# Silu on ScalarE for all experts, the routing exponential as a power on Pool, the last two hidden products in PSUM

## The chip, the cores and the metric

One Trainium2 chip, eight cores. Each core runs the same program on its own 4 of the 32 sequences; the weights are the same on all, and no core talks to another. The metric is the time of one execution on the device, in microseconds, of the slowest core. A profile shows one execution; its times count from the first instruction of the core shown.

In this text TensorE is PE in the profile, VectorE is DVE, ScalarE is ACT, Pool is POOL (GpSimd) and the queue that starts most transfers is SP.

## The reference

A cross-attention layer and a gated mixture-of-experts layer, both added to their input:

```python
x = x + tanh(g_xattn) * xattn(layernorm(x), ctx)       # 8 heads of 64, softmax over 256 columns
x = x + tanh(g_ffn) * ffn(layernorm(x))

# ffn, on 2048 tokens of 256, 256 tokens a core
scores = softmax(xf @ gate_w.T)                         # 8 routed experts
weights, idx = top_k(scores, 2)
h = einsum('td,eid->eti', xf, w1)
g = silu(h) * einsum('td,eid->eti', xf, w3)             # 128 hidden units an expert
eo = einsum('eti,edi->etd', g, w2)
y = sum over the experts of eo * (weight if the expert is one of the token's two, else 0)
z = silu(xf @ ws1.T) * (xf @ ws3.T) @ ws2.T             # one shared expert
```

## The kernel before, in words

The order of work on each of the five engines is written out by hand; semaphores order the engines among themselves. An engine runs its own list strictly in order, so an instruction that waits holds up all that are behind it.

**Precision.** A large product is made of three matmuls: each operand is split into a high part (fp32r, a copy with rounding made by ScalarE) and a low part (the operand minus its high part, made by VectorE or Pool); high by high, low by high and high by low are summed in PSUM.

**Stages.** The first 57 us are attention, in eight half-sequences (`TURNS`), with the splitting of the nine experts' weights (w_raw into w_hi and w_lo) put between. Then come the tokens: 256 a core in two groups of 128, t = 0 and 1 (`PAIRS`). Their layer norm uses a power with exponent -0.5 on Pool for one over the root (L1203, L1245). The rest is the expert stage; expert 0 is the shared one and 1 to 8 are routed, and all nine are computed for all tokens.

**Expert stage.** Experts 0 to 3 (`EARLY`) are computed with tokens as rows (`hidden_by_tokens`), so their hidden product has to be turned by TensorE (`turn_hidden`, L635); experts 4 to 8 have the hidden units as rows from the start (`first`, L647 to L650). The gate and up products h and u of an expert share one PSUM bank, except the last expert's, of which the up product lies in another bank. Per expert: ScalarE computes t = tanh(h / 2) (`tanh_half`, L881). VectorE computes hs = (t + 1) * h (`hidden_gate`, L1098), which is twice silu(h), and g = hs * u (`hidden_up`, L1108), in SBUF. ScalarE copies g to its high part gh (`hidden_high`, L887). The low part gl = g - gh is made on VectorE for experts 0 to 3 out of the turned product in PSUM (`hidden_low_early`, L1113), on Pool for 4 to 6 (L1291) and on VectorE for 7 and 8 (`hidden_low_late`, L1127). TensorE multiplies with w2 (`second`, L731 to L733). For token group 0 VectorE adds the result times the token's combine weight to x1 (`add_expert`, L1119); for group 1 ScalarE scales it (`result_out`, L895) and Pool adds it (L1297), except expert 8, whose group 1 VectorE adds as well, after Pool's eighth addition. The output transfers (L397) follow the last addition of each group.

**What binds the order.** g has three buffers (`G_BUFS`), hs two. There are four banks for gate and up products, so `first(4)` can start only when gl(0) has been read out of its bank, `first(5)` when gl(1) has. `SECONDS_AFTER`, `SPLIT_AFTER` and `ADDED_AFTER` give which second products, splits and additions follow which expert. TensorE's order near the change is: expert 0 of group 1, the logits, expert 1, expert 2, turning of g(0), expert 3, turning of g(1), `first(4)`, `second(0)`, turning of g(2), `first(5)` and so on.

**Routing.** VectorE copies the logits of both groups (128 x 16) to SBUF and takes the top of each token; `ties` and `beats` (128 x 128) compare each expert's logit with each other's; `ties` is multiplied with a constant triangle, one instruction a group (L1146), and added to `beats` (L1151), whose sum over a row is the expert's rank (L1156). `left` is the logit minus the top; ScalarE takes its exponential (L902); VectorE sums it, takes the reciprocal, scales, and keeps those of rank 0 and 1 in `comb` (L1154 to L1166). Since hs is twice silu, the second gate's tanh is halved once (`hgf`, L1086, in the attention stage) and stands in all combine weights. In VectorE's list these steps are mixed with the gate and up steps of experts 0 to 2.

Of the kernel before, what the change touches and what calls it, by code (L numbers as in the profile page):

```python
# [14 lines left out]
P = 128  # L15
# [7 lines left out]
TOK = B * C  # L23
# [99 lines left out]
def build(nc, wqk, wvo, small, xc, xres, w_all, out):  # L123
    with ExitStack() as stack:
# [20 lines left out]
        hgf = sb("hgf", [P, 1])  # L145
# [50 lines left out]
        th = [sb(f"th{q}", [P, TOK]) for q in range(2)]  # L196
# [16 lines left out]
        def up_of(e):  # L213

            return phu[(e + (e == EXPERTS - 1)) % len(phu)][:, TOK:2 * TOK]

# [86 lines left out]
        rexp_done = sem("rexp_done")  # L303
        hu_filled = sem("hu_filled")
        gate_filled = sem("gate_filled")
        th_done = sem("th_done")
        hs_done = sem("hs_done")
# [444 lines left out]
        def _(act):  # L752
# [117 lines left out]
            for e in range(HALVES - 1, EXPERTS):  # L870
                weights_high(e)
            act.wait_ge(bnt_done, PAIRS)
# [4 lines left out]
            def tanh_half(e):  # L877
                act.wait_ge(*((hu_filled, e + 1) if e < EXPERTS - 1 else (gate_filled, 1)))

                need(act, hs_done, e - 1)  # L880
                act.activation(by_pairs(th[e % 2][:, :]), gate_and_up(e)[0], ACT.Tanh, scale=0.5).then_inc(th_done, 1)  # L881

            def hidden_high(e):
# [3 lines left out]
                act.activation(gh[e % G_BUFS][:, :], phu[e][:, 0:TOK] if e < EARLY else g[e % G_BUFS][:, :], ACT.Copy).then_inc(ghi_done, 1)  # L887
# [9 lines left out]
            for e in range(EARLY):  # L897
                tanh_half(e)
                if e == LAG:
                    hidden_high(0)  # L900
                    act.wait_ge(left_done, 1)
                    act.activation(score[:, :, :], left[:, :, :], ACT.Exp).then_inc(rexp_done, 1)  # L902
            hidden_high(1)
            for e in range(EARLY, EXPERTS - 1):
                tanh_half(e)
# [6 lines left out]
            tanh_half(EXPERTS - 1)  # L912
# [6 lines left out]
        def _(dve):  # L919
# [134 lines left out]
            for n in TURNS:  # L1054
# [28 lines left out]
                if n == 4:  # L1083
                    dve.wait_ge(tanh_done, 1)
                    dve.tensor_tensor(tgb[:, :], tg[:, 0:1], kst[:, K_BO:K_BO + 1], ALU.mult).then_inc(tg_done, 1)  # L1085
                    dve.tensor_scalar(hgf[:, :], tg[:, 1:2], 0.5, None, ALU.mult).then_inc(tg_done, 1)  # L1086

                    dve.wait_ge(tg_done, 2)
                    dve.tensor_copy(comb[:, :, 0], hgf[:, :].broadcast_to([P, PAIRS])).then_inc(tg_done, 1)
# [6 lines left out]
            def hidden_gate(e):  # L1096
                dve.wait_ge(th_done, e + 1)
                dve.scalar_tensor_tensor(out=by_pairs(hs[e % 2][:, :]), in0=by_pairs(th[e % 2][:, :]), scalar=1.0, in1=gate_and_up(e)[0],  # L1098
                                         op0=ALU.add, op1=ALU.mult).then_inc(hs_done, 1)

            def hidden_up(e):
                dve.wait_ge(hs_done, e + 1)
# [248 lines left out]
```

## Time and profile before

| | |
|---|---|
| median of 3 runs | 86.92 us (86.79 to 89.5) |
| the profiled execution | 86.77 us, span 85.0 us on its slowest core (core 3; the eight cores 83.9 to 85.0) |
| TensorE matmuls busy | 79.3 us, 93% of the span, 1166 instructions |
| VectorE busy | 61.3 us, 72%, 146 instructions |
| ScalarE busy | 50.4 us, 59%, 89 instructions |
| Pool busy | 48.4 us, 57%, 69 instructions |
| ScalarE tanh of the experts | 9 instructions, 382 ns each |
| VectorE hs of the experts | 9 instructions, 411 ns each |
| last VectorE addition | from 82.34, 0.48 us |

The span is the time from the first to the last instruction of one core in one execution; the execution's own time is a little longer. A busy share is a mean over stages, so the table says which engine is full, not what a stage waits for. In the timelines an instruction's start and length are given; neighbours on one engine overlap by up to 0.1 us, as one starts while the last one's results are written. What stands in brackets is the idle time of the engine ahead of the instruction and which instruction of another engine ended it. A power on Pool is the operation `pow` of two tensors.

### The profile page before, as it was taken

To read this page: it belongs to the slowest core of one execution; us is meant where nothing else is said; L and a number is where in the kernel's file an instruction comes from. 1 tells how busy PE (TensorE), PEld (TensorE's weight loads), DVE (VectorE), ACT (ScalarE), POOL (GpSimd) and SP (SyncE) were. 2 spreads that over 40 slices of the span, in tenths; PEclk is the share of its full clock that TensorE was granted. 3 is DMA by queue.
4 is the path that set the end of the run, shared out by engine and by line. 5 is a ranking of instruction groups with operands and counts; after the bars stand their busy time and mean duration, and the time that the engine had idled before them with its cause. 6 is when DMAs were issued, how large, how long until landed. Compare 5 with 4: busy or idle time off the path is not lost.

```text
span 85.0 us, 2863 instructions; the slowest of 8 cores (83.9 to 85.0 us)
## 1 busy us (share of the span) xinstructions
PE 79.3 (93%) x1166; PEld 68.5 (81%) x1166; DVE 61.3 (72%) x146; ACT 50.4 (59%) x89; POOL 48.4 (57%) x69
## 2 busy tenths in 40 slices
PE   5999999999999999999999999999999899999940
PEld 3555677987799999899888887799899699999830
DVE  4043978788889779788998559665528997858980
ACT  2324479768696596883988837393154544638610
POOL 7233506963038999896998953808380003666760
PEclk9999999999999999999999999999999999999999
DMA  0708826075452463352300000000000000000003
GB/s 13 212 28 257 179 102 184 9 187 149 165 169 44 165 174 72 136 193 71 118 8 0 4 8 0 0 0 8 0 0 0 0 8 0 0 0 0 0 0 123
DMA packets 2892, 5.92 MB, mean 70 GB/s; under 512 B 320, under 2 KB 1216, under 8 KB 2880
## 3 DMA queue, kind: packets, MB, share of 16 engines
q1 hardware_dynamic: 2592, 5.48, 22.1%
q10 hardware_dynamic: 288, 0.26, 1.2%
q8 instruction: 9, 0.15, 0.7%
q14 instruction: 3, 0.02, 0.1%
HBM read 5.48 MB, written 0.26 MB: 68 GB/s over the span
## 4 chain that ended last, share of the span: by engine, by line
PE 71%; DVE 15%; ACT 5%; issue 4%; POOL 1%; ACTq 0%; DVEq 0%; POOLq 0%
PE pa_banks L570 16%; PE ring_banks L532 11%; PE ring_banks L404 6%; PE ring_banks L498 5%; DVE nmax L957 3%; PE ring_banks L473 3%; PE ring_banks L548 3%; PE ring_banks L461 3%; PE ring_banks L506 3%; PE ring_banks L647 3%; PE ring_banks L648 2%; PE ring_banks L650 2%; DVE x L1119 2%; DVE tgb L1085 2%; PE ring_banks L451 2%
## 5 line engine op out<-in xcount | busy, mean ns | idle before, releaser
L957 DVE TENSOR_REDUCE nmax<-ring_banks 128x4 fp32r<-128x1024 f32 x15 | 18.3, 1223 | 5.4 <-PE ring_banks L498 5.2
L796 ACT ACTIVATE ex<-ring_banks 128x1024 f32<-128x1024 f32 x16 | 16.2, 1026 | 5.3 <-PE ring_banks L548 5.2
L1217 POOL TENSOR_TENSOR w_lo<-w_raw,w_hi 128x768 fp32r<-128x768 f32 x9 | 16.5, 1837 | 4.1 <-ACT w_hi L812 2.4
L570 PEld LDWEIGHTS pa_banks<-u,ex 128*64 128x64 f32 x480 | 14.8, 138 | 2.0 <-ACT ex L796 0.8
L570 PE MATMUL pa_banks<-u,ex 128*64 128x65 f32 x480 | 16.2, 224 | 0.2 <-ACT ex L796 0.2
L1297 POOL TENSOR_TENSOR x<-x,ys 128x256 f32<-128x256 f32 x8 | 5.9, 743 | 7.6 <-ACT ys L895 7.2
L812 ACT ACTIVATE w_hi<-w_raw 128x768 fp32r<-128x768 f32 x9 | 7.4, 843 | 0.0
L532 PE MATMUL ring_banks<-xh,kh 64*128 64x256 f32 x64 | 7.3, 302 | 0.0
L498 PE MATMUL ring_banks<-kh,xh 64*128 64x256 f32 x64 | 7.0, 299 | 0.2 <-ACT kh L772 0.2
L947 DVE TENSOR_TENSOR kl<-ring_banks,kh 128x512 fp32r<-128x512 f32 x8 | 5.5, 686 | 1.8 <-ACT kh L772 1.7
L772 ACT ACTIVATE kh<-ring_banks 128x512 fp32r<-128x512 f32 x8 | 4.8, 597 | 3.3 <-PE ring_banks L451 2.4
L881 ACT ACTIVATE th<-ring_banks 128x256 f32<-128x256 f32 x9 | 3.4, 382 | 5.4 <-PE ring_banks L650 3.6
L532 PE MATMUL ring_banks<-xl,kh 64*128 64x256 f32 x64 | 6.5, 278 | 0.0
L532 PE MATMUL ring_banks<-xh,kl 64*128 64x256 f32 x64 | 6.5, 278 | 0.0
L404 PE MATMUL ring_banks<-zeros 128*1 128x256 f32 x25 | 5.4, 391 | 0.9 <-POOL zeros L1186 0.9
L532 PEld LDWEIGHTS ring_banks<-xh,kh 64*128 64x128 f32 x64 | 5.2, 185 | 1.1 <-ACT u L808 0.7
L498 PEld LDWEIGHTS ring_banks<-kh,xh 64*128 64x128 f32 x64 | 5.2, 185 | 1.2 <-ACT kh L772 0.5
L548 PE MATMUL ring_banks<-mx,sel 64*128 64x512 f32 x30 | 6.0, 391 | 0.0
L1098 DVE SCALAR_TENSOR_TENSOR hs<-th,ring_banks 128x256 f32<-128x256 f32 x9 | 3.7, 411 | 2.5 <-ACT th L881 2.5
L647 PE MATMUL ring_banks<-xth,w_hi 128*128 128x256 f32 x20 | 5.5, 294 | 0.0
L1207 POOL TENSOR_TENSOR cl<-xc_s,ch 128x256 fp32r<-128x256 f32 x3 | 2.2, 739 | 5.5 <-ACT ch L755 5.5
L648 PE MATMUL ring_banks<-xth,w_lo 128*128 128x256 f32 x20 | 5.2, 283 | 0.0
(157 smaller groups left out, 201.9 us busy)
## 6 DMA issues: line engine op xcount, KB each, us to landing
w_raw<-in_w_all SPq DMA_DIRECT2D x9, 384.0 KB, 3.2
xc_s<-in_xc SPq DMA_DIRECT2D x1, 512.0 KB, 5.5
xc_s<-in_xc ACTq DMA_DIRECT2D x2, 128.0 KB, 3.9
wqk_s<-in_wqk SPq DMA_DIRECT2D x2, 128.0 KB, 3.7
wvo_s<-in_wvo SPq DMA_DIRECT2D x1, 256.0 KB, 3.0
xc_s<-in_xc SPq DMA_DIRECT2D x1, 256.0 KB, 4.3
xr<-in_xres SPq DMA_DIRECT2D x1, 256.0 KB, 4.1
out<-x SPq DMA_DIRECT2D x2, 128.0 KB, 1.8
```

Source lines behind the costliest of these rows:

```text
L404: pe.matmul(banks[0:1, 0, 0:N], zeros[:, :], zeros[:, :].broadcast_to([P, N]), start=True, stop=True)
L498: mm = pe.matmul(banks[:, g, N * ib:N * ib + N], xh[b][rows, P * ib:P * ib + P], kh[m % 3][rows, p, :], start=(ib == 0), stop=(ib == JB - 1))
L532: pe.matmul(banks[:, g, N * jb:N * jb + N], w[m % 3][rows, p, P * jb:P * jb + P], moving[b][rows, :], start=(step == 0 and jb == 0), stop= ...
L548: mm = pe.matmul(banks[:, g, :].rearrange("j (b i) -> j b i", i=N), sel[rows, p, :], rows_in[rows, :].unsqueeze(1).broadcast_to([C, JB, N] ...
L570: mm = pe.matmul(units[q:q + COLS, JB * heads.index(h) + ib, :], ex[d % 4][:, g, jb, P * ib + q:P * ib + q + COLS], u[b % 2][:, jb, h, :], ...
L647: pe.matmul(bank_, w1_of(w_hi[e], m, db), xth[:, db, :], start=(db == 0), stop=False)
L648: pe.matmul(bank_, w1_of(w_lo[e], m, db), xth[:, db, :], start=False, stop=False)
L796: act.activation(ex[d % 4][:, :, :, :].rearrange("j g b i -> j g (b i)"), ring_of("P", d), ACT.Exp).then_inc(exp_done, 1)
L812: act.activation(w_hi[e][:, :], w_raw[e][:, :], ACT.Copy).then_inc(wh_done, 1)
L957: dve.tensor_reduce(columns, ring_of("S", s).rearrange("i g (b j) -> i g b j", j=N), AX.X, ALU.max, negate=True).then_inc(max_done, 1)
L1217: pool.tensor_tensor(w_lo[e][:, :], w_raw[e][:, :], w_hi[e][:, :].bitcast(F32), ALU.subtract).then_inc(wl_done, 1)
L1297: pool.tensor_tensor(x1[:, 1, :], x1[:, 1, :], ys[e % 2][:, :], ALU.add).then_inc(y2_done[1], 1)
```

## The change

The kernel after differs in four things.

- **Silu.** ScalarE computes silu(h) into hs directly; `tanh_half` becomes `silu`, and `hidden_gate` with its nine VectorE instructions and the th buffers are gone. The buffer of hs is now released by g, its reader. `hgf` is gone and the second gate's tanh is used as it is. A one-element-a-partition silu of no use (`warm`) stands on ScalarE behind the last weights and ahead of the copy of x.
- **The routing exponential** is no longer on ScalarE: Pool computes e to the power of `left` (128 x 16), with a constant tensor `euler` filled at Pool's start. It waits for `left` and stands ahead of Pool's first addition.
- **VectorE's order.** The rank comes first, then g(2), gl(1) and g(3), and only then the wait for the exponential, the sum, the reciprocal and the combine weights.
- **PSUM.** g(7) is written over its own gate product, g(8) into the half bank beside its gate product (`hidden_of`); their gh and gl read it there.

```diff
--- before.py
+++ after.py
@@ declarations
-        hgf = sb("hgf", [P, 1])
+        warm = sb("warm", [P, 1])
+        euler = sb("euler", [P, PAIRS, E_ROUTED])
...
-        th = [sb(f"th{q}", [P, TOK]) for q in range(2)]
         hs = [sb(f"hs{q}", [P, TOK]) for q in range(2)]
...
+        def hidden_of(e):
+
+            return {LATE: phu[3][:, 0:TOK], EXPERTS - 1: phu[0][:, TOK:2 * TOK]}[e] if e >= LATE else g[e % G_BUFS][:, :]
@@ ScalarE
             for e in range(HALVES - 1, EXPERTS):
                 weights_high(e)
+            act.activation(warm[:, :], tg[:, 0:1], ACT.Silu).then_inc(table_done, 1)
             act.wait_ge(bnt_done, PAIRS)
...
-            def tanh_half(e):
+            def silu(e):
                 act.wait_ge(*((hu_filled, e + 1) if e < EXPERTS - 1 else (gate_filled, 1)))
 
-                need(act, hs_done, e - 1)
-                act.activation(by_pairs(th[e % 2][:, :]), gate_and_up(e)[0], ACT.Tanh, scale=0.5).then_inc(th_done, 1)
+                need(act, g_done, e - 1)
+                act.activation(by_pairs(hs[e % 2][:, :]), gate_and_up(e)[0], ACT.Silu).then_inc(silu_done, 1)
...
             for e in range(EARLY):
-                tanh_half(e)
+                silu(e)
                 if e == LAG:
                     hidden_high(0)
-                    act.wait_ge(left_done, 1)
-                    act.activation(score[:, :, :], left[:, :, :], ACT.Exp).then_inc(rexp_done, 1)
@@ VectorE, attention stage
                     dve.tensor_tensor(tgb[:, :], tg[:, 0:1], kst[:, K_BO:K_BO + 1], ALU.mult).then_inc(tg_done, 1)
-                    dve.tensor_scalar(hgf[:, :], tg[:, 1:2], 0.5, None, ALU.mult).then_inc(tg_done, 1)
-
-                    dve.wait_ge(tg_done, 2)
-                    dve.tensor_copy(comb[:, :, 0], hgf[:, :].broadcast_to([P, PAIRS])).then_inc(tg_done, 1)
+                    dve.tensor_copy(comb[:, :, 0], tg[:, 1:2].broadcast_to([P, PAIRS])).then_inc(tg_done, 1)
@@ VectorE, expert stage
-            def hidden_gate(e):
-                dve.wait_ge(th_done, e + 1)
-                dve.scalar_tensor_tensor(out=by_pairs(hs[e % 2][:, :]), in0=by_pairs(th[e % 2][:, :]), scalar=1.0, in1=gate_and_up(e)[0],
-                                         op0=ALU.add, op1=ALU.mult).then_inc(hs_done, 1)
-
             def hidden_up(e):
-                dve.wait_ge(hs_done, e + 1)
+                dve.wait_ge(silu_done, e + 1)
...
-                dve.tensor_tensor(by_pairs(g[e % G_BUFS][:, :]), by_pairs(hs[e % 2][:, :]), gate_and_up(e)[1], ALU.mult).then_inc(g_done, 1)
+                dve.tensor_tensor(by_pairs(hidden_of(e)), by_pairs(hs[e % 2][:, :]), gate_and_up(e)[1], ALU.mult).then_inc(g_done, 1)
...
             def hidden_low_late(e):
                 dve.wait_ge(ghi_done, e + 1)
-                dve.tensor_tensor(gl[e % G_BUFS][:, :], g[e % G_BUFS][:, :], gh[e % G_BUFS][:, :].bitcast(F32), ALU.subtract).then_inc(glo_late, 1)
-
-            hidden_gate(0)
+                dve.tensor_tensor(gl[e % G_BUFS][:, :], hidden_of(e), gh[e % G_BUFS][:, :].bitcast(F32), ALU.subtract).then_inc(glo_late, 1)
+
             hidden_up(0)
...
             dve.tensor_tensor(left[:, :, :], logit[:, :, :], over_experts(top), ALU.subtract).then_inc(left_done, 1)
             dve.tensor_tensor(beats[:, :, :, :], others, own, ALU.is_gt).then_inc(beats_done, 1)
-            hidden_gate(1)
             dve.wait_ge(ties_done, 1)
...
+            dve.wait_ge(beats_done, 2)
+            dve.tensor_reduce(rank[:, :, :], beats[:, :, :, :], AX.X, ALU.add).then_inc(rank_done, 1)
+            hidden_up(2)
+            hidden_low_early(1)
+            hidden_up(3)
             dve.wait_ge(rexp_done, 1)
             dve.tensor_reduce(total[:, :], score[:, :, :], AX.X, ALU.add).then_inc(total_done, 1)
-            dve.wait_ge(beats_done, 2)
-            dve.tensor_reduce(rank[:, :, :], beats[:, :, :, :], AX.X, ALU.add).then_inc(rank_done, 1)
             dve.wait_ge(total_done, 1)
             dve.reciprocal(total[:, :], total[:, :]).then_inc(total_done, 1)
-            hidden_gate(2)
             dve.wait_ge(total_done, 2)
-            dve.scalar_tensor_tensor(out=score[:, :, :], in0=score[:, :, :], scalar=hgf[:, 0:1], in1=over_experts(total),
+            dve.scalar_tensor_tensor(out=score[:, :, :], in0=score[:, :, :], scalar=tg[:, 1:2], in1=over_experts(total),
                                      op0=ALU.mult, op1=ALU.mult).then_inc(score_done, 1)
-            hidden_up(2)
...
-            hidden_low_early(1)
             for e in range(LAG + 1, EXPERTS):
                 if e > LATE:
                     hidden_low_late(e - 1)
-                hidden_gate(e)
-                hidden_up(e)
+                if e > LAG + 1:
+                    hidden_up(e)
@@ Pool
+            pool.memset(euler[:, :, :], float(np.e)).then_inc(euler_done, 1)
...
+            pool.wait_ge(left_done, 1)
+            pool.wait_ge(euler_done, 1)
+            pool.tensor_tensor(score[:, :, :], euler[:, :, :], left[:, :, :], ALU.pow).then_inc(rexp_done, 1)
             for e in range(EARLY, EXPERTS - 1):
                 add_result(e - EARLY)
```

## Rows read from the trace of the kernel before

**Rows 1.** The page: busy us (share) xinstructions; clock granted to TensorE in 40 slices.
```profile
PE 79.3 (93%) x1166; PEld 68.5 (81%) x1166; DVE 61.3 (72%) x146; ACT 50.4 (59%) x89; POOL 48.4 (57%) x69
...
PEclk9999999999999999999999999999999999999999
```

**Rows 2.** Chain of waits, 60 to 70 us: start, length in us, work.
```profile
66.20 0.34 DVE g L1108
```

**Rows 3.** TensorE's timeline from 65 us: start, us, instruction [idle before <-releaser].
```profile
65.90 0.40 PE L628 MATMUL ring_banks<-w_hi,xtl 128*128 128x256 f32 x2
...
66.59 0.44 PE L635 MATMUL ring_banks<-kst,g 128*128 128x128 f32 x2 [0.28 <-DVE g L1108]
...
67.01 0.35 PE L647 MATMUL ring_banks<-xth,w_hi 128*128 128x256 f32 x1
...
69.37 0.36 PE L647 MATMUL ring_banks<-xth,w_hi 128*128 128x256 f32 x1
...
80.82 0.39 PE L731 MATMUL pa_banks<-w_hi,gh 128*128 128x256 f32 x1 [0.25 <-DVE gl L1127]
```

**Rows 4.** VectorE's timeline, 63.9 to 70 us, instructions left out between.
```profile
63.95 0.42 DVE L1098 SCALAR_TENSOR_TENSOR hs<-th,ring_banks 128x256 f32<-128x256 f32 x1 [1.26 <-ACT th L881]
...
64.40 0.42 DVE L1108 TENSOR_TENSOR g<-hs,ring_banks 128x256 f32<-128x256 f32 x1
...
65.23 0.17 DVE L1141 TENSOR_TENSOR left<-logit,top 128x16 f32<-128x16 f32 x1
...
65.31 0.28 DVE L1142 TENSOR_TENSOR beats<-logit 128x128 f32<-128x128 f32 x1
...
65.85 0.35 DVE L1146 TENSOR_TENSOR ties<-ties,kst 128x64 f32<-128x64 f32 x2
...
66.45 0.42 DVE L1113 TENSOR_TENSOR gl<-ring_banks,gh 128x256 fp32r<-128x256 f32 x1
...
69.50 0.48 DVE L1119 SCALAR_TENSOR_TENSOR x<-pa_banks,comb,x 128x256 f32<-128x256 f32 x1
```

**Rows 5.** ScalarE's timeline: the first hidden product's high part.
```profile
65.69 0.38 ACT L887 ACTIVATE gh<-ring_banks 128x256 fp32r<-128x256 f32 x1
```

**Rows 6.** Timelines of VectorE and Pool around 40 us.
```profile
40.13 1.77 DVE L1085 TENSOR_TENSOR tgb<-tg,kst 128x1 f32<-128x1 f32 x1
...
41.83 0.14 DVE L1086 TENSOR_SCALAR hgf<-tg 128x1 f32<-128x1 f32 x1
...
40.05 1.83 POOL L1217 TENSOR_TENSOR w_lo<-w_raw,w_hi 128x768 fp32r<-128x768 f32 x1
```

**Rows 7.** Pool: groups by shape (xcount | busy us, mean ns), then its timeline.
```profile
L1203 POOL TENSOR_TENSOR rstd<-ve,minus_half 128x1 f32<-128x1 f32 x2 | 1.1, 566 | 0.2
...
L1203 POOL TENSOR_TENSOR rstd<-ve,minus_half 128x2 f32<-128x2 f32 x1 | 0.7, 717 | 0.1
...
70.47 0.75 POOL L1297 TENSOR_TENSOR x<-x,ys 128x256 f32<-128x256 f32 x1 [6.89 <-ACT ys L895]
```

**Rows 8.** The tail: timelines of ScalarE, VectorE and Pool from 79.6 us.
```profile
79.61 0.42 ACT L887 ACTIVATE gh<-g 128x256 fp32r<-128x256 f32 x1
...
80.06 0.70 DVE L1127 TENSOR_TENSOR gl<-g,gh 128x256 fp32r<-128x256 f32 x1
...
79.73 2.50 POOL L1297 TENSOR_TENSOR x<-x,ys 128x256 f32<-128x256 f32 x3 [0.33 <-ACT ys L895]
```

**Rows 9.** Timelines of VectorE and Pool around 77 us.
```profile
77.19 0.42 DVE L1108 TENSOR_TENSOR g<-hs,ring_banks 128x256 f32<-128x256 f32 x1
...
77.08 0.74 POOL L1291 TENSOR_TENSOR gl<-g,gh 128x256 fp32r<-128x256 f32 x1 [0.90 <-ACT gh L887]
```

**Rows 10.** ScalarE's timeline at the start and at 60 us, then Pool's.
```profile
1.64 1.28 ACT L760 ACT_TABLE_LOAD   x1 [1.64 <-PEq L1343]
...
59.87 0.38 ACT L873 ACTIVATE x<-pa_banks 128x256 f32<-128x256 f32 x1 [1.75 <-DVE bn6t L1013]
...
60.40 0.55 POOL L1245 TENSOR_TENSOR rstdt<-vet,minus_half 128x1 f32<-128x1 f32 x1
```

More of the change, by code:

```diff
@@ L303, in build @@
         rexp_done = sem("rexp_done")
+        euler_done = sem("euler_done")
         hu_filled = sem("hu_filled")
         gate_filled = sem("gate_filled")
-        th_done = sem("th_done")
-        hs_done = sem("hs_done")
+        silu_done = sem("silu_done")
+        table_done = sem("table_done")
         g_done = sem("g_done")
@@ L886, in hidden_high @@
                 need(act, y2_filled[1], e - G_BUFS + 1)
-                act.activation(gh[e % G_BUFS][:, :], phu[e][:, 0:TOK] if e < EARLY else g[e % G_BUFS][:, :], ACT.Copy).then_inc(ghi_done, 1)
+                act.activation(gh[e % G_BUFS][:, :], phu[e][:, 0:TOK] if e < EARLY else hidden_of(e), ACT.Copy).then_inc(ghi_done, 1)
             def result_out(e):
@@ L897, in _ @@
             for e in range(EARLY):
-                tanh_half(e)
+                silu(e)
                 if e == LAG:
                     hidden_high(0)
-                    act.wait_ge(left_done, 1)
-                    act.activation(score[:, :, :], left[:, :, :], ACT.Exp).then_inc(rexp_done, 1)
             hidden_high(1)
             for e in range(EARLY, EXPERTS - 1):
-                tanh_half(e)
+                silu(e)
                 for done in SPLIT_AFTER[e]:
@@ L911, in _ @@
             hidden_high(EXPERTS - 2)
-            tanh_half(EXPERTS - 1)
+            silu(EXPERTS - 1)
             result_out(EXPERTS - LAG - 2)
```

## The prediction

> **What bounds the kernel now.** I read the page first, then the chain of waits, then the timeline of each engine from 57 us on, where all edited work lies but one. TensorE is busy for 79.3 of the 85.0 us at a granted clock of full speed in every slice [rows 1]: a change pays only if it makes TensorE start something sooner, or shortens what follows its last matmul. In the edited stretch the chain leaves TensorE once more for long: it runs through VectorE's routing work to the product g of expert 1 [rows 2]. The reader is to see the hole that this makes: the matmuls of expert 3 end at 66.30, the transposes of g(1) start at 66.59, and the first weights-stationary expert (4) starts at 67.01, 0.14 us after gl(0) ended at 66.87 [rows 3, 4]. From there the matmuls follow each other up to an idle quarter of a us ahead of 80.82 [rows 3]. So two places count: what lies ahead of gl(0) on VectorE, and the tail behind gl(8).
>
> **Silu on ScalarE.** Nine tanh become nine silu, the same operands, so I take the same duration. Nine VectorE instructions (hs, 0.42 each [rows 4]) go. Only two lie on the path to gl(0): hs(0) starts at 63.95 when the tanh is there; now g(0) starts at 63.95 instead of 64.40, so the logits, top, ties, left and beats come 0.45 earlier; then hs(1) goes too, from between beats (65.31) and the ties pair (65.85), so that the pair follows beats by some 0.2. Unhindered, the pair would start near 65.07 and g(1) run from 65.4 to 65.8. But gl(0) needs gh(0), which ScalarE gives at 66.07 [rows 5], since the transposes of g(0) stand in TensorE's order behind expert 2. gl(0) would run 66.10 to 66.52 and expert 4 start at 66.66: a gain of **0.35 us**, not 0.75. Afterwards VectorE's relief is slack, since TensorE is dense. The removed exponential of 16 columns on ScalarE costs and gives nothing; it stood in idle time.
>
> **The halved gate scalar.** At 41.83 its instruction and the wait behind it go; the chain passes there, the copy would start some 0.15 earlier [rows 6]. TensorE has other work for part of that; I take **-0.1** (0 to -0.17). The fill of 16 columns with e is at Pool's start, in its wait for the first statistics: 0.
>
> **The power on Pool.** Two questions: how long, and whom does it hold up. Before has the same operation with one column (0.566) and with two (0.717) [rows 7]. 0.151 a column gives 0.717 + 14 x 0.151 = **2.83 us** for 16; the lower bound is 0.72, if the second column showed a fixed step, the upper about 3.1. It starts about 0.08 after left ends. left ended at 65.40, now 64.95: the power asks at 65.03, the running beats comparison ends near 65.10. As a mere latency 2.83 is free: the sum, reciprocal and scaling were moved behind g(3), combine weights would be there near 68.8, and the first reader, an expert's addition, starts at 69.50 [rows 4], less 0.35. Pool itself was idle for 6.89 us up to 70.47 [rows 7].
>
> Whom it holds up is the point. VectorE's tgb has one column, two operands in SBUF, and took 1.77 us: it was issued at 40.13, Pool's w_lo subtraction had started at 40.05 and ended at 41.88, and tgb ended 0.02 later [rows 6]. The pattern repeats at gl(8), 0.70 instead of 0.42, against Pool's adds [rows 8]. A product with one operand in PSUM is not touched: g at 77.19 took its 0.42 inside Pool's subtraction at 77.08 [rows 9]. So a VectorE instruction with two SBUF operands waits for the whole Pool instruction. Behind left stand on VectorE: beats, the two ties products (two SBUF operands), g(1), gl(0), the beats sum (two SBUF operands). The power's request at 65.03 comes ahead of the first ties product's at 65.07, and in any case ahead of the second's. That product then ends at 65.10 + 2.83 + 0.02 = 67.95. Queued behind it, in order: g(1), for which TensorE's transposes and, through the hs buffer, silu(3) wait, then gl(0), for which expert 4 waits. From the start of the ties pair (65.85) to expert 4 (67.01) is 1.16 us, less about 0.2 for the first product: 0.94 to 0.96. Expert 4 starts at 67.95 + 0.94 = 68.89, against 67.01: **+1.88 us** in place of -0.35. All later work moves with TensorE; VectorE catches up behind it, as the hs instructions are gone, and combine weights (near 71.0) still precede the first second-layer result (71.1 or so).
>
> What no row shows is whether a power holds VectorE off as an addition or subtraction does: no two-operand VectorE instruction meets a power before. If it doesn't, the term is -0.35; if it does, +1.88. I take +1.88, because tgb is the nearest row: same form of instruction on Pool, two SBUF operands and one result.
>
> The Trainium skill (SBUF — State Buffer, "Who interferes with whom") states the pair of ports shared by VectorE and GpSimd as an exclusive lock held for the whole instruction, whatever it computes. By that rule the term is +1.88, and by a reading in which a power only touches its 16 columns at either end it would be -0.35; tgb's 1.77 us agrees with the rule.
>
> **The table.** Silu adds a table load ahead of a one-column warm-up. The load at the start took 1.28 [rows 10]. ScalarE is idle for 1.75 us up to 59.87; from 58.12 the load ends at 59.4 and the warm-up (about 0.2) at 59.6. Even a later copy of x would cost nothing until it ends after Pool's rstdt at 60.95 [rows 10], so 0.7 us more are covered. I take 0, with +0.3 as the other end.
>
> The Trainium skill (ScalarE: Activation LUTs, "What ACT_TABLE_LOAD costs") adds a drain of about 1.38 us to each switch. An estimate by that page is 58.12 + 2.66 + 0.2 + 0.38 = 61.36 for the copy, 0.3 to 0.4 late.
>
> **The tail.** Products 7 and 8 stay in PSUM: gh(8) reads PSUM (0.38 for 0.42), and gl(8) has one SBUF operand, so 0.42 and no wait for Pool instead of 0.70. gh(8) stands behind the copy of expert 5's result on ScalarE, which ended at 79.65 (Pool's addition of it followed at 79.73); with the usual overlap it starts at 79.57 at best, against 79.61; gl(8) ends near 80.41 instead of 80.76 [rows 8]. Expert 8's last matmuls started 0.06 after gl(8) ended and still would not be the limit; the four last VectorE additions run back to back and move with gl(8). Pool's three additions, 2.50 us to 82.23, lose their wait for gl(8) of about 0.27 and end at 81.96, just in time for the last one. So **-0.35 us** (-0.1 if Pool's additions keep their length).
>
> **The sum** stands against the profiled execution, 86.77 us, of which 85.0 is the span and 1.8 lies around it; the median of the runs shown, 86.92, is 0.15 above. 86.77 - 0.10 + 1.88 - 0.35 = **88.2 us**, 1.6% slower.
>
> **Rivals.**
> 1. *The power holds nobody up* (on the other side, faster). 86.77 - 0.10 - 0.35 - 0.35 = 85.97, about **86.0**. For it: a power is mostly arithmetic and has only 16 columns; and it decides as soon as the power ends before 65.4. Against: tgb.
> 2. *It gets in later.* If both ties products go first, the power runs 65.4 to 68.2, g(1) and gl(0) pass (one operand in PSUM), and the beats sum waits: it ends at 68.3, g(2) near 69.0, gl(1) near 69.4. Expert 5 needs gl(1) and starts at 69.5 against 69.37: +0.1. 86.77 - 0.10 + 0.10 - 0.35 = **86.4**. Against: the times of request.
> 3. *It is shorter*, since columns after the second come cheaper. At 1.6 us the term is 0.65: **87.0**. From 0.6 us on it costs more than nothing.
> 4. *The hole costs TensorE its clock.* TensorE would have no matmul from 66.30 to about 68.5. Before has no such hole, and a clock of 1.0 throughout [rows 1]. If it fell to the lower level for one expert's block (67.01 to 69.37, 2.4 us [rows 3], doubled): **90.6**.
> 5. *The table is late*, by 0.3 on top of any of these; or a copy needs the other table again, at two loads an expert, 18 x 1.28 = 23 us. Against the last: one load served copies, tanh and exponentials before.
>
> **How the numbers follow.** The forecast has 0.45, rival 1 0.26, rival 2 0.08, rival 3 0.10, rival 4 0.07, the rest 0.04; 0.3 for the table may come on top with 0.2. The predicted time is the forecast's, 88.2; its own range is 87.8 (shorter by two columns' worth) to 88.8 (power 3.1, table late). For 8 in 10 the range must reach rival 1, at its early end 85.9, and stop short of rival 4: 85.9 to 88.8. About 2% is what a measurement here tells from no change, that is 85.1 and 88.6. Slower than that: a fifth of the forecast, rival 4 and rest, 0.20; faster: 0.03; within: 0.77.
>
> **What would show it.** A power of about 2.8 us on Pool from 65.1; the first or second ties product drawn out to 2.5 us or more, ending with the power; TensorE idle from 66.3 to 68.5; hence expert 4 near 68.9. Rival 1: ties products of 0.22 during the power, expert 4 at 66.7. Rival 2: the beats sum drawn out. The table load between 58 and 59.5 with no later start of tn behind rstdt. gl of experts 7 and 8 at 0.42. What would make the prediction wrong: a power that lets VectorE through, or one much shorter than linear growth says.

## The result, and the profile after

The changed kernel takes 86.35 us (median of 22 runs, 86.12 to 87.83), the kernel before 88.07 (22 runs beside them, 86.7 to 92.72). The comparison leaves disturbed executions out, so its ratio is not that of the medians: **0.9896, 95% interval 0.987 to 0.9922**. The change makes the kernel about 1% faster, 0.7 to 1.1 us. That is less than the 2% which the prediction takes for the least that tells from no change, but the interval leaves no change out. Slower by 1.6% had been forecast. The profiled execution took 86.17 us against 86.77.

The page of the changed kernel: its span, the busy times with their shares, and TensorE's granted clock in 40 slices.

```profile
span 84.4 us, 2857 instructions; the slowest of 8 cores (83.4 to 84.4 us)
...
PE 78.9 (94%) x1166; PEld 68.5 (81%) x1166; DVE 57.5 (68%) x136; ACT 51.6 (61%) x90; POOL 51.4 (61%) x71
...
PEclk9999999999999999999999999999999999999999
```

Against [rows 1], TensorE does the same 1166 matmuls at the same clock; VectorE has lost 10 instructions and Pool works 3 us more.

VectorE's and Pool's timelines where the forecast turned on the power (start, us, instruction, [idle before and its releaser]):

```profile
63.75 0.42 DVE L1104 TENSOR_TENSOR g<-hs,ring_banks 128x256 f32<-128x256 f32 x1 [1.25 <-ACT hs L887]
...
64.57 0.17 DVE L1136 TENSOR_TENSOR left<-logit,top 128x16 f32<-128x16 f32 x1
64.66 0.28 DVE L1137 TENSOR_TENSOR beats<-logit 128x128 f32<-128x128 f32 x1
64.86 0.38 DVE L1140 TENSOR_TENSOR ties<-ties,kst 128x64 f32<-128x64 f32 x2
65.16 0.41 DVE L1104 TENSOR_TENSOR g<-hs,ring_banks 128x256 f32<-128x256 f32 x1
65.90 0.42 DVE L1109 TENSOR_TENSOR gl<-ring_banks,gh 128x256 fp32r<-128x256 f32 x1 [0.34 <-ACT gh L893]
66.25 0.28 DVE L1145 TENSOR_TENSOR beats<-beats,ties 128x128 f32<-128x128 f32 x1
...
67.88 0.17 DVE L1153 TENSOR_REDUCE total<-score 128x2 f32<-128x16 f32 x1
...
64.82 3.03 POOL L1296 TENSOR_TENSOR score<-euler,left 128x16 f32<-128x16 f32 x1 [1.43 <-DVE left L1136]
```

The power (L1296) runs from 64.82 to 67.85, 3.03 us, 2.91 in six of the eight cores. Under it VectorE runs the pair of ties products in 0.38 (0.35 in [rows 4]) and the beats sum at 66.25 in its usual 0.28, all with two operands in SBUF. Nothing is held up. gl(0) at 65.90 waits for ScalarE (0.34), as worked out, and not for g(1).

TensorE's timeline at the hole of [rows 3]:

```profile
65.71 0.40 PE L633 MATMUL ring_banks<-w_hi,xtl 128*128 128x256 f32 x2
65.95 0.38 PE L640 MATMUL ring_banks<-kst,g 128*128 128x128 f32 x2
66.47 0.36 PE L652 MATMUL ring_banks<-xth,w_hi 128*128 128x256 f32 x1
```

The transposes of g(1) no longer wait, and expert 4 starts at 66.47, 0.15 after gl(0) ended.

The chain of waits at the end (start, us, work), then Pool's timeline, in which the three additions are one line and the third also stands alone, and VectorE's:

```profile
78.65 0.48 ACT ys L901
...
79.20 0.75 POOL x L1292
...
80.08 0.76 POOL x L1292
...
80.94 0.76 POOLq L124
```

```profile
79.20 2.50 POOL L1292 TENSOR_TENSOR x<-x,ys 128x256 f32<-128x256 f32 x3 [0.32 <-ACT ys L901]
...
80.97 0.72 POOL L1292 TENSOR_TENSOR x<-x,ys 128x256 f32<-128x256 f32 x1
...
81.80 0.48 DVE L1115 SCALAR_TENSOR_TENSOR x<-ring_banks,comb,x 128x256 f32<-128x256 f32 x1 [0.38 <-POOL x L1292]
```

(The chain puts the third of Pool's steps down to its queue.) The chain runs through ScalarE's scaling of expert 5's result, three additions on Pool whose starts (79.20, 80.08, 80.97) lie 0.88 to 0.89 apart though each lasts 0.72 to 0.75, and the last addition on VectorE, which stood idle for 0.38 us and starts 0.10 after Pool's last one ended. The three together last 2.50, exactly as in [rows 8].

**Where the time went.** Execution times differ by more than these terms, and the difference is there early: tgb, VectorE's one-column product near 40 us, starts between 39.12 and 40.13 on the eight cores of the changed kernel. Differences between two starts on one core are steady to 0.02 or 0.03 us. So I read five of them on every core and give the median. The stages are: tgb to the next nmax (the reduction behind it on VectorE); tgb to the last token statistics (which contains the first); statistics to tn (the normalised tokens); tn to TensorE's expert 4; expert 4 to the last addition. Of most experiments one or two executions are on record. Their times are not used, since single cores can be late for other reasons: in subtraction_first (88.95 us) tgb starts at 41.64 on one core and at 39.26 to 39.84 on the others.

| kernel | tgb-nmax | tgb-stats | stats-tn | tn-expert 4 | expert 4-last addition |
|---|---|---|---|---|---|
| before | 1.95 | 19.28 | 1.66 | 5.95 | 15.30 |
| after | 1.76 | 19.10 | 1.66 | 5.61 | 15.31 |
| after_again | 1.76 | 19.11 | 1.65 | 5.61 | 15.30 |
| hgf_back | 1.95 | 19.27 | 1.65 | 5.61 | 15.32 |
| sbuf_products | 1.76 | 19.10 | 1.66 | 5.61 | 15.30 |
| subtraction_first | 1.76 | 19.11 | 1.65 | 6.85 | 15.32 |
| sum_first | 1.76 | 19.11 | 1.65 | 5.61 | 16.03 |
| one_addition_less | 1.77 | 19.11 | 1.66 | 5.60 | 14.85 |
| one_less_sbuf | 1.76 | 19.10 | 1.66 | 5.61 | 15.22 |
| exp_on_scalar | 1.76 | 19.11 | 1.66 | 5.61 | 16.44 |
| no_warm_up | 1.76 | 19.11 | 1.66 | 6.09 | 15.32 |
| tanh_kept | 1.76 | 19.11 | 1.65 | 5.94 | 15.32 |
| seconds_earlier | 1.77 | 19.10 | 1.66 | 5.60 | 15.49 |
| five_on_vector | 1.77 | 19.12 | 1.65 | 5.61 | 15.30 |

The change gains 0.18 in the attention stage, 0.34 ahead of expert 4, nothing in the tail: 0.52 us, or 0.6%.

### The profile page after: what moved, and what is told of

It is laid out like the page before. It is cut to its first block, busy times and chain, and to the rows that moved or that the text cites. A ratio compares the mean times of both kernels' runs of the same rounds, so it can differ in the third digit from the quotient of the medians.

```text
span 84.4 us, 2857 instructions; the slowest of 8 cores (83.4 to 84.4 us)
## 1 busy us (share of the span) xinstructions
PE 78.9 (94%) x1166; PEld 68.5 (81%) x1166; DVE 57.5 (68%) x136; ACT 51.6 (61%) x90; POOL 51.4 (61%) x71
## 4 chain that ended last, share of the span: by engine, by line
PE 84%; ACT 4%; DVE 3%; POOL 3%; issue 2%; POOLq 1%; DVEq 0%
PE pa_banks L575 18%; PE ring_banks L537 13%; PE ring_banks L409 6%; PE ring_banks L503 5%; PE ring_banks L553 4%; PE ring_banks L478 3%; PE ring_banks L652 3%; PE ring_banks L466 3%; PE ring_banks L511 3%; PE ring_banks L653 3%; PE ring_banks L655 3%; POOL x L1292 2%; PE ring_banks L456 2%; PE ring_banks L629 2%; ACT kh L777 1%
## 5 line engine op out<-in xcount | busy, mean ns | idle before, releaser
L887 ACT ACTIVATE hs<-ring_banks 128x256 f32<-128x256 f32 x9 | 3.5, 386 | 5.6 <-PE ring_banks L655 3.7
L786 ACT ACTIVATE mx<-ring_banks 97x256 fp32r<-97x256 f32 x8 | 3.1, 385 | 3.5 <-PE ring_banks L511 3.4
```

## The experiments

### Does the power hold VectorE up, and why not

**port_probes** is a kernel of its own: nine stages, in each of which VectorE runs short multiplications back to back while Pool runs one instruction.

```diff
+ narrow(probes[1], 24)   # VectorE: 128x16, both operands in SBUF
+ pool.tensor_tensor(outs[1], big_a, big_b, ALU.subtract)              # 128x768
+ narrow(probes[2], 32)
+ pool.tensor_tensor(outs[2][:, 0:16], euler[:, 0:16], left[:, 0:16], ALU.pow)
...
```

> A kernel of its own that computes nothing of the reference: stages in which VectorE runs short multiplications of two SBUF operands (128x16, tiles probe_*; 128x256, tiles wide_*) back to back while Pool runs one instruction. Theory 1 (an instruction on Pool holds the second operand's port for its whole length, except a power): beside the 128x768 subtraction one probe waits 1.8 us, beside the 128x16 power none over 0.25. Theory 2 (Pool holds the port only while it reads or writes, and a power reads its columns, computes, then writes): beside the 128x16 power at most one probe at the start is longer by some hundredths, beside a 128x64 power (some 10 us) a few short holds in groups, and the 128x16 subtraction holds for less than 0.2. Theory 3 (Pool loses the port to a VectorE that asks back to back): no probe waits, Pool's instructions grow. The forecast had a hold of the power's whole 3 us. wide_alone tells whether 0.70 is what a two-operand 128x256 takes by itself: about 0.42 if not.

Measured: Pool's timeline of four stages:

```profile
5.49 1.80 POOL L117 TENSOR_TENSOR out<-big_a,big_b 128x768 f32<-128x768 f32 x1 [1.01 <-ACT ps L64]
9.63 2.90 POOL L119 TENSOR_TENSOR out<-euler,left 128x16 f32<-128x16 f32 x1 [2.34 <-ACT ps L64]
12.90 10.55 POOL L121 TENSOR_TENSOR out<-euler,left 128x64 f32<-128x64 f32 x1 [0.37 <-ACT ps L64]
23.82 0.22 POOL L123 TENSOR_TENSOR out<-big_a,big_b 128x16 f32<-128x16 f32 x1 [0.37 <-ACT ps L64]
```

VectorE's probes beside them, by tile and stretch (number, shortest/median/longest in ns, first and last start): beside the subtraction; at the start of the 16-column power; in the rest of it; at the start of the 64-column power; in some 5 us of the rest; beside the 16-column subtraction.

```profile
L77 DVE TENSOR_TENSOR probe_sub<-a,b x17: 163/164/1783, 5.4 to 8.4; 128x16 f32<-128x16 f32 x17
...
L77 DVE TENSOR_TENSOR probe_pow<-a,b x5: 164/164/202, 9.6 to 10.0; 128x16 f32<-128x16 f32 x5
...
L77 DVE TENSOR_TENSOR probe_pow<-a,b x29: 164/170/174, 9.9 to 12.3; 128x16 f32<-128x16 f32 x29
...
L77 DVE TENSOR_TENSOR probe_pow<-a,b x4: 162/170/303, 12.9 to 13.3; 128x16 f32<-128x16 f32 x4
...
L77 DVE TENSOR_TENSOR probe_pow<-a,b x62: 162/173/184, 13.2 to 18.4; 128x16 f32<-128x16 f32 x62
...
L77 DVE TENSOR_TENSOR probe_sub<-a,b x3: 160/177/201, 23.8 to 24.0; 128x16 f32<-128x16 f32 x3
```

The 128x256 multiplication alone, in the groups by shape (xcount, busy us, mean ns):

```profile
L82 DVE TENSOR_TENSOR wide_alone<-a,b 128x256 f32<-128x256 f32 x6 | 2.1, 421 | 0.4 <-ACT ps L64 0.4
```

One probe beside the subtraction took 1783 ns, its whole length. Beside the 16-column power one took 202 instead of 164, and the others up to 12.4 us no more than 174; beside the 64-column power (10.55 us) one took 303, and the 62 next no more than 184. The last tenth of a us of the first power and the last 5 us of the second had no probes beside them. The holds, 0.04 us for 16 columns and 0.14 for 64, grow by about 2.2 ns a column; the subtraction takes 1.80 us for 768 columns, which is 2.3 ns a column. And the subtraction of 16 columns, which lasts 0.22 us and not 2.9, held a probe by the same 0.04 (201). So over these four the hold goes with the columns and not with the operation or its length. That Pool reads its columns once at the start and then computes without holding anybody is what fits (theory 2, but in a single hold); what Pool does inside is not seen. The 64-column power also gives the price: (10.55 - 2.90) / 48 = 0.159 us a column.

The Trainium skill (SBUF — State Buffer, "Who interferes with whom") gives the exclusive lock for the whole instruction. The subtraction agrees (1783 ns); the power does not, and for it the measurement decides.

**subtraction_first** asks the same inside the kernel, at the same place in the order.

```diff
             pool.wait_ge(euler_done, 1)
+            pool.tensor_tensor(scratch, w_raw[0], w_hi[0], ALU.subtract)   # 128x768
             pool.tensor_tensor(score, euler, left, ALU.pow)
```

> The changed kernel with a subtraction of 128x768 columns (its result unused) put on Pool between the wait for left and the power. If a subtraction holds VectorE's two-operand instructions where the power does not: the first ties product ends with it (about 1.84 us drawn out), expert 4 starts 1.15 us later after tn, 6.76 instead of 5.61, and the rest is unchanged (15.3). If the ties products are let through in this place as they were beside the power, for whatever reason of order or place: 5.61.

Measured: 6.85 from tn to expert 4, 1.24 late. VectorE's and Pool's timelines, core 1:

```profile
64.48 2.04 DVE L1141 TENSOR_TENSOR ties<-ties,kst 128x64 f32<-128x64 f32 x2
66.45 0.41 DVE L1105 TENSOR_TENSOR g<-hs,ring_banks 128x256 f32<-128x256 f32 x1
...
64.44 1.83 POOL L1297 TENSOR_TENSOR scratch<-w_raw,w_hi 128x768 f32<-128x768 f32 x1 [1.43 <-DVE left L1137]
66.23 2.91 POOL L1298 TENSOR_TENSOR score<-euler,left 128x16 f32<-128x16 f32 x1
```

The pair of ties products is drawn out from 0.38 to 2.04 us, and g(1) behind it starts at 66.45. The power follows at 66.23, and holds nothing up. (The beats sum, two operands in SBUF, took 0.28 in it, at 67.12.) So the reading of the order was right, Pool's request does come first; what was wrong was to give the power the price of a subtraction. The delay came out 0.09 longer than I had worked out.

### What makes the power free

**sum_first** puts VectorE's old order back.

```diff
-            dve.wait_ge(beats_done, 2)
-            dve.tensor_reduce(rank[:, :, :], beats[:, :, :, :], AX.X, ALU.add).then_inc(rank_done, 1)
-            hidden_up(2)
-            hidden_low_early(1)
-            hidden_up(3)
             dve.wait_ge(rexp_done, 1)
             dve.tensor_reduce(total[:, :], score[:, :, :], AX.X, ALU.add).then_inc(total_done, 1)
+            dve.wait_ge(beats_done, 2)
+            dve.tensor_reduce(rank[:, :, :], beats[:, :, :, :], AX.X, ALU.add).then_inc(rank_done, 1)
...
+            hidden_up(2)
             dve.wait_ge(score_done, 1)
...
             dve.wait_ge(comb_done, 1)
+            hidden_low_early(1)
+            hidden_up(3)
```

> The changed kernel with VectorE's old order: the wait for the exponential and the sum stand ahead of the rank, g(2), gl(1) and g(3). The power ends 2.91 to 3.03 us after it starts, so the sum starts 1.6 us later than the beats sum allows. Theory (the new order is what makes the power free): gl(1) ends near 69.45 on the clock of the changed kernel's trace, expert 5 starts 0.76 us later, from expert 4 to the last addition 16.07 instead of 15.31. Rival (TensorE has work enough to cover it): 15.31 to 15.5.

Measured: 16.03, on the single cores 15.96 or 16.10 (the power took 2.91 or 3.03 us). Core 0, where it took the longer time:

```profile
65.92 0.28 DVE L1145 TENSOR_TENSOR beats<-beats,ties 128x128 f32<-128x128 f32 x1
67.56 0.17 DVE L1148 TENSOR_REDUCE total<-score 128x2 f32<-128x16 f32 x1 [1.36 <-POOL score L1296]
...
68.18 0.42 DVE L1104 TENSOR_TENSOR g<-hs,ring_banks 128x256 f32<-128x256 f32 x1
...
68.72 0.43 DVE L1109 TENSOR_TENSOR gl<-ring_banks,gh 128x256 fp32r<-128x256 f32 x1
```

VectorE waits 1.36 us for the power; gl(1) starts at 68.72, and expert 5 waits for it. 0.65 to 0.79 us is what the new order saves. That is more than the 0.52 of the whole change.

**exp_on_scalar** computes the exponential on ScalarE, as before, but beside silu.

```diff
                     hidden_high(0)
+                    act.wait_ge(left_done, 1)
+                    act.activation(score, left, ACT.Exp)
-            pool.tensor_tensor(score, euler, left, ALU.pow)
```

> The changed kernel with the routing exponential back on ScalarE, between gh(0) and silu(3), so that the table is loaded for it and once more for silu. By the rows (1.28 us a load, no idle time around it): silu(3) starts near 68.7 instead of 66.15, gh(1) and gl(1) follow, expert 5 1.14 us late, from expert 4 to the last addition 16.45 instead of 15.31. An estimate by the Trainium skill (ScalarE: Activation LUTs, What ACT_TABLE_LOAD costs), with 1.38 us of drain more at each switch: 3.9 us late, 19.2.

Measured: 16.44, 1.13 late. ScalarE's timeline, core 0:

```profile
65.38 0.38 ACT L893 ACTIVATE gh<-ring_banks 128x256 fp32r<-128x256 f32 x1
65.77 1.28 ACT L908 ACT_TABLE_LOAD   x1
67.07 0.21 ACT L908 ACTIVATE score<-left 128x16 f32<-128x16 f32 x1
67.30 1.28 ACT L887 ACT_TABLE_LOAD   x1
68.59 0.38 ACT L887 ACTIVATE hs<-ring_banks 128x256 f32<-128x256 f32 x1
```

Each switch costs 1.28 us and no more: the load starts 0.01 after gh(0) ends at 65.76, and the exponential 0.02 after the load. Silu and this exponential on one engine would have turned the 0.52 gained into 0.6 lost. The drain that the Trainium skill (ScalarE: Activation LUTs, "What ACT_TABLE_LOAD costs") adds to a switch, 1.38 us, shows at neither.

**no_warm_up** takes the one-column silu away.

```diff
-            act.activation(warm[:, :], tg[:, 0:1], ACT.Silu)
```

> The changed kernel without the one-column silu, so that the table load stands right ahead of silu(0), behind the copy of xt that ends at 62.90 on the changed kernel's clock. Silu(0) 0.87 us late, g(1) and gl(0) behind it on VectorE, expert 4 0.45 us late: 6.06 after tn instead of 5.61. Rival (a load placed by the compiler elsewhere, or covered): 5.61.

Measured: 6.09, so 0.48 late. In the changed kernel the load sits in ScalarE's idle time ahead of the copy of x; its timeline:

```profile
56.35 1.58 ACT L817 ACTIVATE w_hi<-w_raw 128x768 fp32r<-128x768 f32 x2
57.95 1.28 ACT L877 ACT_TABLE_LOAD   x1
59.24 0.20 ACT L877 ACTIVATE warm<-tg 128x1 f32<-128x1 f32 x1
59.68 0.39 ACT L879 ACTIVATE x<-pa_banks 128x256 f32<-128x256 f32 x1 [0.24 <-DVE bn6t L1017]
```

The copy of x starts when the statistics release it, as in [rows 10]. One useless instruction is worth 0.48 us.

### The terms of the gain

**tanh_kept** has all of the change but silu.

```diff
-                act.activation(hs, gate, ACT.Silu)
+                act.activation(th, gate, ACT.Tanh, scale=0.5)
+            hidden_gate(e) on VectorE ahead of each hidden_up(e)
-            act.activation(warm[:, :], tg[:, 0:1], ACT.Silu)
```

> The changed kernel with tanh on ScalarE and VectorE's nine hs instructions back (the halving of the gate left out, so the expert part comes out doubled), the power on Pool, VectorE's new order and the products in PSUM kept. If silu alone gives the 0.34 us ahead of expert 4: 5.95 after tn. If the power holds VectorE up a little: more than 5.95. From expert 4 to the last addition 15.3 if VectorE's relief is slack.

Measured: 5.94 and 15.32. The 0.34 ahead of expert 4 is silu's alone (5.94 here, 5.95 before), and the 7 VectorE instructions saved behind it are worth nothing.

**hgf_back** puts the halving and its wait back.

```diff
+                    dve.tensor_scalar(hgf[:, :], tg[:, 1:2], 0.5, None, ALU.mult)
+                    dve.wait_ge(tg_done, 2)
                     dve.tensor_copy(comb[:, :, 0], ...)
```

> The changed kernel with the halving of the second gate and the wait behind it put back on VectorE (its result unused). If these two stood on the path: from the start of tgb to the next nmax 1.95 us instead of 1.76, and the token statistics 0.18 us later after tgb (19.28 instead of 19.09). If TensorE's other work covers part of it, as the forecast took: 0.10 at the statistics.

Measured: 1.95 and 19.27, the whole 0.17 to 0.19 in both. VectorE's timeline in the changed kernel:

```profile
40.13 1.77 DVE L1089 TENSOR_TENSOR tgb<-tg,kst 128x1 f32<-128x1 f32 x1
41.82 0.15 DVE L1090 COPY comb<-tg 128x2 f32<-128x2 f32 x1
41.89 1.21 DVE L961 TENSOR_REDUCE nmax<-ring_banks 128x4 fp32r<-128x1024 f32 x1
```

The copy starts at 41.82, where the halving did in [rows 6], and nmax at once behind it. tgb itself still loses 1.77 us to Pool's w_lo subtraction.

### The tail

**sbuf_products** takes products 7 and 8 back to SBUF.

```diff
-            return {LATE: phu[3][:, 0:TOK], EXPERTS - 1: phu[0][:, TOK:2 * TOK]}[e] if e >= LATE else g[e % G_BUFS][:, :]
+            return g[e % G_BUFS][:, :]
```

> The changed kernel with the hidden products of experts 7 and 8 back in SBUF. Forecast: gl(7) and gl(8) 0.70 instead of 0.42, the last addition 0.35 us later after expert 4's start (15.66 instead of 15.31). Rival, from the chain of the changed kernel: the three dependent additions on Pool (starts 0.86 to 0.88 apart) set the end, so gl(8) is late without cost: 15.31 to 15.35.

Measured: 15.30. gl(8) is drawn out beside Pool's additions again (alone, a two-operand product of this shape took 0.42 in the probes), and it costs nothing:

```profile
79.50 0.77 DVE L1123 TENSOR_TENSOR gl<-g,gh 128x256 fp32r<-128x256 f32 x1 [0.47 <-ACT gh L893]
```

**one_addition_less** and **one_less_sbuf** shorten Pool's chain by leaving out expert 7's part of group 1.

```diff
-            result_out(LATE)
-            for e in range(EXPERTS - 1 - EARLY, EXPERTS - 1):
+            for e in range(EXPERTS - 1 - EARLY, EXPERTS - 2):
                 add_result(e)
```

> The changed kernel without the addition of expert 7's result to token group 1 (neither ScalarE's scaling nor Pool's addition; the output lacks this part). Theory that Pool's chain of three dependent additions ends last: the last VectorE addition follows its neighbour by 0.40, from expert 4 to it 14.87 instead of 15.31. Rival (VectorE's own additions end last): 15.3.

> The same without expert 7's addition to group 1, and with the hidden products of experts 7 and 8 in SBUF. If the forecast's 0.35 us for the products in PSUM was real but covered by Pool's chain, it appears here: gl(8) 0.7 us, from expert 4 to the last addition 15.2, that is 0.3 to 0.35 over the run with the products in PSUM. If it was no term at all: 14.87 in both.

Measured: 14.85 and 15.22. With a Pool addition less the end comes 0.46 earlier, the last addition starts 0.40 behind its neighbour on VectorE, and then the products in SBUF cost 0.37. So the forecast's 0.35 is real as VectorE's own term, and Pool's chain covers it whole.

### The difference between kernels, and two attempts

**after_again** is the changed kernel once more.

> The changed kernel as it is, beside the kernel before on one chip. Within one core the trace of the changed kernel is 0.18 us shorter from tgb to the token statistics, 0.34 shorter from tn to expert 4 and equal from expert 4 to the last addition: 0.52 in all. Theory A (the gain is these two stages): 0.5 to 0.6 us between the fast runs, ratio near 0.994. Theory B (something ahead of 38 us gains as well): 0.9 us again, ratio near 0.990, and an earlier tgb in most cores.

Measured: 86.45 us (4 runs) against 87.86 (7 runs), ratio 0.9895, interval 0.9786 to 1.0003; the stages are those of the first run to 0.01. tgb starts at 39.01 to 40.31, so the place of theory B shows nothing, and the interval decides nothing.

**seconds_earlier** tries to start Pool's last additions earlier.

```diff
-SECONDS_AFTER = {..., 7: [4], 8: [5, 6], ...}
+SECONDS_AFTER = {..., 7: [4, 5], 8: [6], ...}
+                result_out(3) ahead of hidden_high(6) on ScalarE
```

> An attempt at a better kernel: the changed one with second(5) ahead of first(8) on TensorE and the scaling of expert 3 ahead of gh(6) on ScalarE, so that Pool's last three additions start earlier. Theory (Pool's chain sets the end): from expert 4 to the last addition 15.1 instead of 15.31, if TensorE doesn't wait for expert 3's scaling. Rival (gl(8), now later, and VectorE's additions become the end): 15.3 to 15.6.

Measured: 15.49, and 0.9919 (0.988 to 0.9959) against the kernel before; a loss of 0.18 to the changed kernel. Pool's timeline:

```profile
76.83 0.74 POOL L1289 TENSOR_TENSOR gl<-g,gh 128x256 fp32r<-128x256 f32 x1 [1.28 <-ACT gh L893]
77.53 4.27 POOL L1295 TENSOR_TENSOR x<-x,ys 128x256 f32<-128x256 f32 x5
```

An addition that waits only for ScalarE starts 0.70 after the gl ahead of it (76.83, 77.53), the ones that wait for each other 0.88 to 0.89 apart. Five additions now stand in one chain, 4.27 us long, behind a gl(6) that waits longer for ScalarE (1.28 us of idle time, where it was 0.92). The idle time that Pool had between its additions is gone, and the end waits for the chain as before.

**five_on_vector** gives expert 5's group-1 addition to VectorE.

```diff
-            result_out(EXPERTS - LAG - 2)          # ScalarE, expert 5
+            add_expert(5, 1)                       # VectorE, behind gl(8), out of PSUM
-            for e in range(EXPERTS - 1 - EARLY, EXPERTS - 1):
+            for e in (4, 6, 7):
                 add_result(e)
```

> An attempt at a better kernel: in the changed one VectorE adds expert 5's result to group 1 out of PSUM, behind gl(8), in place of ScalarE's scaling and Pool's addition; gh(8) no longer stands behind that scaling, and Pool's chain at the end has two additions. Theory (that chain and ScalarE's order set the end): gl(8) near 78.9 instead of 79.43 on the changed kernel's clock, from expert 4 to the last addition 15.1 to 15.2 instead of 15.31. Rival (the added VectorE instruction, 0.40, becomes the end): 15.3 to 15.5. Against the kernel before, 0.6 to 0.7 us in one core's stages; the ratio says whether the 0.9 us measured so far holds with more runs.

Measured: 15.30, no gain, and 0.9956 (0.9915 to 0.9997) against the kernel before. The timelines of ScalarE and Pool:

```profile
78.90 0.38 ACT L893 ACTIVATE gh<-ring_banks 128x256 fp32r<-128x256 f32 x1 [0.96 <-PE ring_banks L738]
...
80.27 1.61 POOL L1292 TENSOR_TENSOR x<-x,ys 128x256 f32<-128x256 f32 x2 [1.22 <-DVE x L1114]
```

gh(8) still starts only at 78.90, released by TensorE and not by g(8): its buffer is expert 5's, and is free when expert 5's second product has been made. So VectorE's new addition runs late, Pool's chain of two starts at 80.27, and ends where three had ended. My number missed for that wait, which I had left out.

## Why the prediction was wrong

**The step that failed** is the one behind "I take +1.88, because tgb is the nearest row". The power on Pool was priced as a holder of VectorE's two-operand instructions for its whole length. Measured: two products drawn out by 0.03 together, -0.34 us ahead of expert 4 in place of +1.88. The row of tgb was read rightly, and subtraction_first shows that the mechanism, its place and its victim were right for a subtraction (+1.24). What does not carry over is the hold's length: it goes with the columns that Pool works on, and a power of 16 columns held VectorE up for 0.04 of its 2.9 us. The prediction said that no row showed this, and weighed it with 0.45 against 0.26. It had the reason at hand, under rival 1 ("a power is mostly arithmetic"), and did not look for its size: its own row has a power of one column with 0.57 us, and beside it in the trace stands a plain addition of the same shape with 0.19. Pool's timeline of the changed kernel shows the same pair:

```profile
59.95 0.19 POOL L1238 TENSOR_TENSOR vet<-mvt,eps 128x1 f32<-128x1 f32 x1 [0.85 <-DVE mvt L1019]
60.21 0.55 POOL L1240 TENSOR_TENSOR rstdt<-vet,minus_half 128x1 f32<-128x1 f32 x1
```

What the power takes beyond the addition, and the 0.15 to 0.16 of each further column, held nobody; the 0.002 us a column of the hold is the pace of a subtraction.

**Its other terms.**
- Silu ahead of expert 4, -0.35 unhindered: 0.34, with gh(0) as the new limit, as worked out. tanh_kept shows it alone.
- The halved gate, -0.10: 0.18. TensorE's cover, for which I had cut the term, is not there, and the copy's step was 0.18 to begin with (41.83 to 42.01), not 0.15.
- The power's duration, 2.83: 2.91 to 3.03, within the upper bound of 3.1.
- The table, 0: the load ran from 57.95 to 59.23 as forecast, and cost nothing.
- The tail, -0.35: **0.00**. The failed step is "lose their wait for gl(8) of about 0.27". The three additions on Pool last 2.50 us with and without that contention: each waits for the one before it, and their starts lie 0.88 to 0.90 apart before (79.73, 80.63, 81.51) and 0.88 to 0.89 after. So the 0.27 was no wait for gl(8). Even "-0.1 if Pool's additions keep their length" was too much: before, too, the last VectorE addition (82.34) started 0.11 after Pool's last had ended (82.23), and 0.48 behind its neighbour, where 0.40 is possible (one_addition_less).
- The new order of VectorE was costed at nothing, as cover for a latency. sum_first shows what the cover is worth, 0.65 to 0.79 us.

**The sum** with the measured terms is 86.77 - 0.18 - 0.34 - 0.00 = 86.25 us, against 86.17 profiled and a median of 86.35. Rival 1, at 86.0, was what happened, with the tail term too large and the halved gate too small. The median lies in the stated range, since that was stretched to reach rival 1 on the other side; the direction was wrong.

**What stays open.** The stages of one core account for 0.6%; the first comparison gave 0.8 to 1.3% and leaves 0.994 out. Later ones gave 0.9895 (0.9786 to 1.0003), and 0.9956 (0.9915 to 0.9997) for five_on_vector, whose stages equal the changed kernel's; both hold 0.994. seconds_earlier, whose stages say 0.996, gave 0.9919 (0.988 to 0.9959). The stages measured begin near 40 us; the start of tgb, which holds all before it, varies by 1 us from core to core, more than the 0.3 us in question. The spans of all eight cores narrow it down. They are on record for 17 executions of the changed kernel that its comparison keeps, and for 20 of the kernel before, chosen alike, most of them taken beside the experiments. The median of the eight cores is 84.05 us after and 84.62 before in the mean, 0.57 less, which agrees with the 0.52 of the stages; the slowest core is 84.55 against 85.27, 0.7 less. So a typical core gains what the stages say, and part of what the ratio shows beyond that lies in how far the slowest core trails the others (its span is 84.3 to 84.9 us after, 84.7 to 86.5 before). Why it trails less, or whether that is chance, is not settled.

## What to carry to other kernels

A row shows a mechanism at one operation's price: before carrying a wait over to another operation, ask which part of the instruction causes it, reading or computing, and whether a small case (one column against two, a power against an addition) separates them. A slow engine is free as long as nobody waits for it soon: the change, with its power of 3 us, gains only because three products were moved ahead of the wait for it. At the end of a kernel look at every chain that ends there: where two end together, shortening one gives nothing.

## What the runs showed of the hardware

- A power on Pool held VectorE's instructions with two SBUF operands for 0.04 us (16 columns) and 0.14 us (64 columns) at its start, and took 2.90 and 10.55 us; a subtraction held them for 0.04 us (16 columns, 0.22 us long) and 1.8 us (768 columns, all its length).
- A table switch between silu and the exponential on ScalarE took 1.28 us, with neighbours 0.01 to 0.02 us away on both sides.
- Additions of 128x256 on Pool that wait for each other started 0.88 to 0.90 us apart, each 0.72 to 0.75 us long; one that does not wait for the instruction ahead of it started 0.70 behind.
